# Head of the selective scan: two low parts moved to the sparse stage, input projections in a row, B's diagonals 1 to 3 on GpSimd

### Which function is being tuned?

```python
h = silu(x @ w_gate) * (x @ w_up)
h_sparse = keep_two_largest_of_four(abs(h), h)      # the sparse stage
x = x + h_sparse @ w_down

x = resid * rsqrt(mean(resid * resid) + eps) * norm_w   # the scan's stage
skip, x = x @ W_skip.T, x @ W_in.T
x = silu(causal_conv(x, conv_w) + conv_b)           # four taps
delta = softplus(x @ W_d1.T @ W_d2.T + b_d2)
Bt, Ct = x @ W_Bm.T, x @ W_Cm.T
def step(h, inp):                                   # 256 steps
    x_t, d_t, b_t, c_t = inp
    h = exp(d_t[:, :, None] * A) * h + (d_t * x_t)[:, :, None] * b_t[:, None, :]
    return h, einsum('ben,bn->be', h, c_t)
y = (ys + x * W_D) * silu(skip)
return resid + y @ W_out.T
```

### What does the change do?

- Of the experts' low parts, number 10 moves from the head of the scan's stage (VectorE) to behind the second gating of the sparse stage, and number 11 to the sparse stage's end.
- TensorE does the four input projections in a row, each signalled by itself, and then the four skip projections into another bank; ScalarE applies Silu to all of them in one instruction.
- VectorE copies z of tile 0 first and that of tile 1 only after the low part of tile 0; ScalarE takes the absolute value of tile 1 from the bank.
- B's diagonals 1 (VectorE before), 2 and 3 (GpSimd before) are all on GpSimd, behind the first low part; the product of tile 1 comes after the three. The transpose of tile 1 moves from behind the inputs of unit 2 to behind those of unit 3.
- The first unit's scans wait for one decay each, and the delta of tile 1 (`with_log(1)`) comes after them.
- `less_high` comes behind `sums`, and the warming matmuls change a little in number.

```diff
--- before.py
+++ after.py
@@ -1104,6 +1104,8 @@
                     eng.wait_ge(cleared, 1)
                 gated(u)
                 if u < 4:
+                    if u == 1:
+                        split.low(eng, "dve", 10)
                     if u:
                         wins(0, u)
                     else:
@@ -1128,6 +1130,7 @@
             for j in PLACES:
                 counted(FQ - 1, j)
                 keep(FQ - 1, j)
+            split.low(eng, "dve", 11)
 
         return (OUT, LN), o_ps, x_r
 
@@ -1156,7 +1159,7 @@
     with ExitStack() as ctx:
         sb, ps = tiles_of(ctx, nc)
         UNITS, NB, LAG, ND = KE * NQ, 6, 3, 3
-        TURN_AT, HIGH_AFTER, LESS_AT, LOW_AFTER = {2: 1, 5: 2, 9: 3}, {2: 1, 6: 2, 10: 3}, {3: 1, 6: 2, 10: 3}, {3: 1, 7: 2, 11: 3}
+        TURN_AT, HIGH_AFTER, LESS_AT, LOW_AFTER = {3: 1, 5: 2, 9: 3}, {2: 1, 6: 2, 10: 3}, {3: 1, 6: 2, 10: 3}, {3: 1, 7: 2, 11: 3}
         DX_AFTER = {1: 2, 5: 3}
         LAST_Q = (NQ - 1) * NN
         LOGS_AFTER = {2: 2, 4: 3}
@@ -1210,6 +1213,7 @@
         xnT1_r, z_act, mv5_r = sem("xnT1_r"), sem("z_kept_r"), sem("mean_var5_r")
         padded, in_ps, cin_r, pad_r, gt_r, first_r, tap_r, cv_r, x2_r = (
             sem(n) for n in ("padded", "in_ps", "conv_in_r", "carried_r", "gate_r", "first_tap_r", "tap_r", "conv_r", "x2_r"))
+        gate_ps = sem("gate_ps")
         d1_ps, d1_r, d2_ps, z_r, az_r, ez_r, lz_r, dl_r, dx_r = (
             sem(n) for n in ("d1_ps", "d1_r", "d2_ps", "z_r", "abs_r", "exp_r", "ln_r", "delta_r", "dx_r"))
         bc_r = nm.bc_kept
@@ -1270,12 +1274,11 @@
 
                 eng.wait_ge(cin_r, e + 2 if e else 1)
                 eng.tensor_scalar(cin[:, e, OWN, 0:KC - 1], cin[:, e, 0, P:], small.carry, None, ALU.mult).then_inc(pad_r, 1)
-            eng.wait_ge(bt_r, 1)
-            eng.wait_ge(diag_dve, 2)
-            diagonal(eng, 2).then_inc(diag_pool, 1)
+            eng.wait_ge(low_r, 1)
+            for q in (1, 2, 3):
+                diagonal(eng, q).then_inc(diag_pool, 1)
             eng.wait_ge(dl_r, 2)
             product(eng, 1).then_inc(dx_pool, 1)
-            diagonal(eng, 3).then_inc(diag_pool, 1)
             eng.wait_ge(c_in, 16)
             for k in range(UNITS - 1):
                 q = k % NQ
@@ -1310,25 +1313,37 @@
             for e in range(KE):
                 cols = slice(e * P, (e + 1) * P)
                 if e >= 3:
-                    eng.wait_ge(cin_r, e - 1)
-                    eng.wait_ge(gt_r, e - 2)
+                    eng.wait_ge(first_r, e - 2)
                 for k in range(KD):
                     if e == 0 and k == 1:
                         eng.wait_ge(xnT1_r, 1)
-                    eng.matmul(IN[e % 3][:, 0:S], w["m_in"][0][:, k, cols], nm.xnT[:, k, :], start=(k == 0), stop=(k == KD - 1))
+                    mm = eng.matmul(IN[e % 3][:, 0:S], w["m_in"][0][:, k, cols], nm.xnT[:, k, :], start=(k == 0), stop=(k == KD - 1))
+                mm.then_inc(in_ps, 1)
+            for e in range(KE):
                 for k in range(KD):
-                    mm = eng.matmul(IN[e % 3][:, S:S + P], w["m_skip"][0][:, k, cols], nm.xnT[:, k, OWN_T],
+                    mm = eng.matmul(TR[:, e * P:(e + 1) * P], w["m_skip"][0][:, k, e * P:(e + 1) * P], nm.xnT[:, k, OWN_T],
                                     start=(k == 0), stop=(k == KD - 1))
-                mm.then_inc(in_ps, 1)
+            mm.then_inc(gate_ps, 1)
             for name in ("m_d1", "m_bc", "m_d2"):
                 eng.wait_ge(w[name][1], 16)
-            for e in range(KE):
-                eng.wait_ge(x2_r, e + 1)
-                d1_mm = eng.matmul(D1, w["m_d1"][0][:, e, :], x2[:, e, :], start=(e == 0), stop=(e == KE - 1))
-                if e == KE - 1:
-                    d1_mm.then_inc(d1_ps, 1)
-                bc_mm = eng.matmul(BC[0:2 * NS, 0:S], w["m_bc"][0][:, e, :], x2[:, e, :], start=(e == 0), stop=(e == KE - 1))
-            bc_mm.then_inc(bc_ps, 1)
+
+            def to_delta(i):
+                e = i
+                eng.wait_ge(x2_r, i + 1)
+                return eng.matmul(D1, w["m_d1"][0][:, e, :], x2[:, e, :], start=(i == 0), stop=(i == KE - 1))
+
+            def to_bc(i):
+                e = i
+                return eng.matmul(BC[0:2 * NS, 0:S], w["m_bc"][0][:, e, :], x2[:, e, :], start=(i == 0), stop=(i == KE - 1))
+
+            to_delta(0)
+            to_bc(0)
+            to_delta(1)
+            to_bc(1)
+            to_delta(2)
+            to_bc(2)
+            to_delta(3).then_inc(d1_ps, 1)
+            to_bc(3).then_inc(bc_ps, 1)
 
             def z(e):
                 eng.matmul(Z[e], w["m_d2"][0][:, e * P:(e + 1) * P], d1[:, :], start=True, stop=True).then_inc(d2_ps, 1)
@@ -1362,13 +1377,16 @@
                 if k >= 2:
                     eng.wait_ge(h_r, k - 1)
                 if k == 0:
+                    eng.wait_ge(z_r, 1)
+                if k == 1:
+                    eng.wait_ge(z_act, 1)
+                if k == 0:
+                    eng.wait_ge(diag_dve, 1)
+                elif k < NQ:
+                    eng.wait_ge(diag_pool, k)
+                if k == 2:
                     eng.wait_ge(z_r, 2)
-                if k == 1:
                     eng.wait_ge(z_act, 2)
-                if k < 2:
-                    eng.wait_ge(diag_dve, k + 1)
-                elif k < NQ:
-                    eng.wait_ge(diag_pool, k - 1)
                 for a in range(2):
                     if q == 0:
                         eng.wait_ge((high_r, low_r)[a], e + 1)
@@ -1416,29 +1434,30 @@
             z(0)
             z(1)
             eng.wait_ge(b2_r, 1)
+            eng.wait_ge(gt_r, 1)
             for k in range(NBLK):
                 mm = eng.transpose(TR[:, k * NS:(k + 1) * NS], b_twice[:, k, :, :].rearrange("p g t -> p (g t)"),
                                    nm.ident[0:NS, 0:NS])
             mm.then_inc(bt_ps, 1)
             z(2)
             z(3)
-            nm.warm(eng, SPARE, 4)
+            nm.warm(eng, SPARE, 3)
             turn(0)
             eng.wait_ge(w["m_out"][1], 16)
-            nm.warm(eng, SPARE, 5)
+            nm.warm(eng, SPARE, 4)
             finished = [NQ * e + 2 * NQ for e in range(KE - 1)]
             turned_after = (13, 14, 16)
             for k in range(UNITS + LAG):
                 if k < UNITS:
                     inputs(k)
-                if k in LESS_AT:
-                    less_high(LESS_AT[k])
                 if k < LAG:
-                    nm.warm(eng, TR, (0, 3, 3)[k])
+                    nm.warm(eng, TR, (5, 3, 3)[k])
                 if k in TURN_AT:
                     turn(TURN_AT[k])
                 if k >= LAG:
                     sums(k - LAG)
+                if k in LESS_AT:
+                    less_high(LESS_AT[k])
                 if k in finished:
                     output(finished.index(k))
                 if k in turned_after:
@@ -1483,24 +1502,25 @@
                 if e:
                     eng.activation(cin[:, e, :, KC - 1:], rows, ACT.Copy).then_inc(cin_r, 1)
                 eng.activation(cv[:, e, :, :], rows, ACT.Copy, scale=small.conv_w[:, e * KC + KC - 1:(e + 1) * KC]).then_inc(first_r, 1)
-                eng.activation(gate[:, e, :], IN[e % 3][:, S:S + P], ACT.Silu).then_inc(gt_r, 1)
-                if e:
-                    convolved(e - 1)
-            convolved(KE - 1)
+                if e == 2:
+                    convolved(0)
+            convolved(1)
+            eng.wait_ge(gate_ps, 1)
+            eng.activation(gate[:, :, :], TR[:, :].rearrange("p (e t) -> p e t", e=KE), ACT.Silu).then_inc(gt_r, 1)
+            convolved(2)
+            convolved(3)
             eng.preload_act_table_set("natural_log_exp_and_others")
 
             def logs(e):
 
-                if e == 0:
-                    eng.wait_ge(d2_ps, 1)
-                elif e == 1:
-                    eng.wait_ge(z_r, 1)
+                if e < 2:
+                    eng.wait_ge(d2_ps, e + 1)
                 else:
                     eng.wait_ge(z_act, 2)
                 if e >= 2:
                     eng.wait_ge(dl_r, e - 1)
                 tile = az[:, e % 2, :]
-                if e == 0:
+                if e < 2:
                     eng.activation(tile, Z[e], ACT.Abs, bias=small.b_d2[:, e:e + 1]).then_inc(az_r, 1)
                 else:
                     eng.activation(tile, delta[:, e, :], ACT.Abs).then_inc(az_r, 1)
@@ -1521,7 +1541,7 @@
                 e, q = k // NQ, k % NQ
                 at = e * NS + q * NN + n
                 op = eng.activation(dec[:, k % ND, n, :], delta[:, e, :], ACT.Exp, scale=A[:, at:at + 1])
-                if n == NN - 1:
+                if k == 0 or n == NN - 1:
                     op.then_inc(dec_r, 1)
 
             def decays(k, states=range(NN)):
@@ -1581,8 +1601,6 @@
             eng.tensor_scalar(nm.xnT[:, 1, :], NORM_T[1][:, 0:S], small.norm_w[:, 1:2], None, ALU.mult).then_inc(xnT1_r, 1)
             eng.wait_ge(ln.xn_r, 1)
```

(17 more changed lines are left out.)

### What does the profiler show before the change?

The page is one execution under the profiler, slowest core; times in us unless marked ns, Lnnn a source line. Parts: engine busy times, 40 slices in busy tenths (PEclk is TensorE's granted clock), DMA queues, the critical chain, the costliest instruction groups (busy, mean ns, idle before and its releaser), DMA issues.

```text
span 191.5 us, 3693 instructions; the slowest of 8 cores (190.5 to 191.5 us)
## 1 busy us (share of the span) xinstructions
PE 177.0 (92%) x1315; PEld 156.2 (82%) x1315; DVE 151.3 (79%) x348; ACT 118.9 (62%) x258; POOL 65.1 (34%) x73
## 2 busy tenths in 40 slices
PE   7999999979889899999999899899999899999993
PEld 7888666557778699968946788899999698999993
DVE  1768679276969877978897999999999777999841
ACT  2464887993757635541478889997850069867330
POOL 4370356581210200003110399899995110000000
PEclk9999999999999999999999999999999999999999
DMA  6999999995000000000000600000515991000000
GB/s 143 244 328 322 315 327 330 348 329 207 2 0 3 0 0 0 3 0 0 2 0 2 216 7 2 3 2 0 179 71 187 285 298 57 0 3 0 0 0 27
DMA packets 5089, 20.31 MB, mean 106 GB/s; under 512 B 960, under 2 KB 1616, under 8 KB 3408
## 3 DMA queue, kind: packets, MB, share of 16 engines
q1 hardware_dynamic: 5072, 20.08, 33.2%
HBM read 19.94 MB, written 0.14 MB: 105 GB/s over the span
## 4 chain that ended last, share of the span: by engine, by line
PE 61%; DVE 23%; ACT 8%; issue 4%; POOL 2%; DVEq 0%; POOLq 0%; ACTq 0%
PE m_y L1391 6%; PE m_u L1376 5%; PE a_m L113 4%; ACT m_decay L1523 3%; DVE m_conv L1595 3%; PE a_m L438 2%; PE a_scoresT L426 2%; PE e_out L1762 2%; DVE s_won L1072 2%; PE e_turned L1803 2%; PE e_out L1764 2%; PE e_out L1763 2%; PE s_gate_up L1019 2%; PE e_gate L1764 2%; PE e_gate L1763 2%
## 5 line engine op out<-in xcount | busy, mean ns | idle before, releaser
L1646 DVE TENSOR_TENSOR_SCAN m_h<-m_decay,m_u 128x256 f32<-128x256 f32 x64 | 37.7, 662 | 0.8 <-ACT m_decay L1523 0.6
L1523 ACT ACTIVATE m_decay<-m_deltaT,m_A 128x256 f32<-128x256 f32 x64 | 26.9, 500 | 1.5 <-DVE m_h L1646 1.4
L221 DVE TENSOR_TENSOR experts_low<-experts,experts_high 128x768 fp32r<-128x768 f32 (+1 forms) x26 | 22.7, 900 | 0.0
L214 ACT ACTIVATE experts_high<-experts 128x768 fp32r<-128x768 f32 (+1 forms) x30 | 22.0, 795 | 0.0
L1376 PE MATMUL m_u<-m_b_diag,m_dxT 128*128 128x256 f32 x128 | 19.7, 296 | 1.5 <-ACT m_deltaT L1550 0.8
L1284 POOL TENSOR_TENSOR m_h<-m_h,m_C 128x512 f32<-128x512 f32 x15 | 19.0, 1286 | 2.6 <-DVE m_h L1646 2.6
L1376 PEld LDWEIGHTS m_u<-m_b_diag,m_dxT 128*128 128x128 f32 x128 | 16.5, 190 | 2.4 <-ACT m_deltaT L1550 1.0
L1391 PE MATMUL m_y<-m_h,identity 128*128 128x128 f32 x128 | 16.6, 275 | 0.0
L1391 PEld LDWEIGHTS m_y<-m_h,identity 128*128 128x128 f32 x128 | 15.6, 192 | 0.1
L1910 DVE SCALAR_TENSOR_TENSOR e_act<-e_up,e_share,e_silu 128x96 f32<-128x96 f32 (+2 forms) x34 | 8.9, 319 | 4.1 <-ACT e_silu L1847 2.3
L622 ACT ACTIVATE a_probsT<-a_scoresT 128x512 f32<-128x512 f32 x16 | 8.7, 595 | 3.4 <-PE a_scoresT L426 3.3
(11 more groups left out here) (392 smaller groups left out, 502.0 us busy)
## 6 DMA issues: line engine op xcount, KB each, us to landing
experts<-in_experts SPq DMA_DIRECT2D x9, 1152.0 KB, 15.5
f_gate<-in_f_gate SPq DMA_DIRECT2D x1, 1024.0 KB, 9.8
f_up<-in_f_up SPq DMA_DIRECT2D x1, 1024.0 KB, 12.7
f_down<-in_f_down SPq DMA_DIRECT2D x1, 1024.0 KB, 15.4
m_C<-c_scratch SPq DMA_DIRECT2D x1, 1024.0 KB, 6.1
wq<-in_wq SPq DMA_DIRECT2D x2, 256.0 KB, 4.3
wk<-in_wk SPq DMA_DIRECT2D x2, 256.0 KB, 5.4
m_in<-in_m_in SPq DMA_DIRECT2D x1, 512.0 KB, 16.0
```

What stands on the lines that cost most here:

```text
L214: eng.activation(high[:, at], whole[:, at], ACT.Copy).then_inc(self.high_r, 1)
L221: eng.tensor_tensor(low[:, at], whole[:, at], high[:, at].bitcast(F32), ALU.subtract).then_inc({"dve": self.low_dve_r, "pool": self.low_po ...
L1523: op = eng.activation(dec[:, k % ND, n, :], delta[:, e, :], ACT.Exp, scale=A[:, at:at + 1])
L1646: op = eng.tensor_tensor_scan(hb[k % NB][:, n, :], dec[:, k % ND, n, :], ins[:, n, :], 0.0, ALU.mult, ALU.add)
```

### How fast was the old version?

| | |
|---|---|
| median of 3 runs | 193.2 us (193.17 to 193.58) |
| the profiled execution | 193.29 us, span 191.5 us |
| spans of the cores | 190.5 to 191.5 us |
| granted TensorE clock | 0.998 to 1.0 on all cores |
| busy | TensorE 177.0 us (92%), VectorE 151.3 (79%), ScalarE 118.9 (62%), GpSimd 65.1 (34%) |
| the 64 scans (L1646) | 37.7 us, 662 ns each in the records |
| the sparse stage's last keep to the first scan | 85.03 to 108.70 us |
| first scan to the end of the last | 108.70 to 147.5 us |

### What was predicted before the run?

The prediction took dependent steps up to the first scan, then VectorE's 64 scans (37.7 us), as the limit; +0.6 - 0.45 - 0.35 + 1.5 = +1.3 us gave 194.4 us; it predicted 194.3 us, range 192.6 to 195.1.

### What happened to the run time?

The kernel needs nearly the same time, 0.39% more.

The changed kernel took 194.04 us, median of 4 runs (193.80 to 194.22), beside 193.19 us of the kernel before (193.09 to 193.58). The ratio is 1.0039, with a 95% interval of 1.0027 to 1.0052: slower by about 0.75 us. The granted clock was 0.998 to 1.0 on all cores in these runs.

The account below looks back on a forecast made before the run.

Parts of the forecast that it names:

- the first convolution input would come 0.45 us earlier: Head: the first convolution input no longer waits for the skip projection behind it, -0.45 us.
- the low parts taken out of the head give nothing there: Head: the low parts taken away ended before the convolution could start, so they give no gain.
- the two low parts cost the sparse stage 0.6 us: Sparse stage: two low parts of about 0.95 us each, moved there, cost together +0.6 us.
- The one behind the second gating: Sparse stage: this low part falls into a 0.48 us gap; about 0.45 us is pushed to the stage's end.
- The one at the end: Sparse stage: the low part put at its end falls into 0.79 us of waiting and costs 0.15 us.
- one copy of z less is worth 0.35 us: Head: one copy of z leaves the path before B's transposes, -0.35 us.
- the first scans would start about 0.9 us earlier still: Scan: without B's diagonal 1 ahead, first scans start about 0.9 us earlier; the gain is waited away from the fourth unit.
- product, transpose, high part and decays of unit 3 would be 1.5 us late: Scan: three diagonals on GpSimd ahead of the product delay ScalarE's high part; everything from the fourth unit on about +1.5 us.
- The product's end: Scan: GpSimd's product, behind three diagonals of 1.90 us each, ends near 114.45 where it ended at 111.78.

### Why was the prediction right in its direction and cause, and where its sizes were off?

**The main cause.** The change made the kernel 0.39% slower by the ratio of all runs (medians 194.04 and 193.19 us) because its part at the scan puts three diagonals of B, 5.81 us in all, on GpSimd in front of the product of tile 1, and that product's transpose behind the inputs of unit 3 on TensorE. ScalarE, which makes the decays in between, stood idle for 2.67 us instead of 0.69, and the scans of unit 3 waited for decays for 2.11 us instead of 0.47. Two runs show it from both sides. Without the part at the scan, the low parts and the input projections alone gave a ratio of 0.9975 (0.9964 to 0.9987); with it the ratio is 1.0039, so that part costs 0.64%, about 1.2 us. And with the diagonals left on GpSimd, but the product ahead of the third, the transpose behind the inputs of unit 2 and the subtracting matmul ahead of the sums, the ratio was 0.9978 (0.9968 to 0.9987). It is thus not that the diagonals are made on GpSimd, but the order of what stands behind them. The 1.0039 comes from another series than the other two ratios, each taken against the kernel before in its own series, with a granted clock of 0.997 to 1.0 in all three; the steps between them, 0.6%, are well over the intervals.

**Where the place of each thing matters.** Of the orders of these three that were tried on the changed kernel, only the one with all of them put back was faster than the kernel before; the subtracting matmul was never put back alone, nor with only one of the other two. The transpose alone gave nothing (1.0047), since the product still ended behind three diagonals. The product alone made it worse (1.0100), since its transpose stood behind inputs that now waited 1.70 us for the third diagonal. Product and transpose together brought unit 3 back to its old place (9.66 us after the low part of tile 0; 9.58 before, 11.58 with the change) and yet gave only 1.0021, because the subtracting matmul stood behind the sums of unit 0 and units 4 and 5 waited 0.93 and 0.38 us for their decays. In the changed kernel itself the subtracting matmul's place costs nothing that the trace shows: it ran from 115.77 to 116.25, and ScalarE took its result at 117.03, straight from the decays of unit 3. It became a wait only where the product stood ahead of the third diagonal, and the inputs of unit 3, and with them all that follows on TensorE, waited for that diagonal. That run was made where the granted clock was 0.98 to 0.99 and the one with all three back where it was 1.0; each ratio is against the kernel before on its own chip, but how much of the 0.43% between them goes by the chip was not measured.

**Step by step.** The prediction said 194.3 us.

- That the first convolution input would come 0.45 us earlier without the skip projection behind it: the first tap starts 0.44 us earlier, counted from the sum into X.
- That the low parts taken out of the head give nothing there: held as far as the runs show. In the kernel before they ended 0.70 us before the first tap, and with them moved alone the ratio was 1.0003, which is the sum of this step and the next.
- That the two low parts cost the sparse stage 0.6 us: this step failed. The stage grew by 0.10 us, in this trace and in that of the kernel with only the low parts and the input projections changed, and the run with the low parts alone excludes a net cost of 0.6. The one behind the second gating fills the 0.48 us in which VectorE waits for the absolute value. Its record is 0.95 us long, but the next instruction starts 0.87 us after it, and the comparison came 0.31 us later, counted from the first gating (2.65 us instead of 2.34). Between that comparison and the next gating there had been slack: their starts lay 0.54 us apart (71.41 and 71.95), with the change 0.34 (71.29 and 71.63). So only 0.11 us reached the rest of the stage, where the prediction let all of 0.45 pass. The one at the end was set down at 0.15 and cost nothing: the sum into X comes 1.22 us behind the start of the last keep, 1.21 before.
- That one copy of z less is worth 0.35 us: the stretch from the copy of the first projection to the low part of tile 0 became 0.25 us shorter.
- That the first scans would start about 0.9 us earlier still: 0.54. They start 1.53 us after the low part of tile 0 instead of 2.07. The second copy of z (0.48 us) now stands there in place of the diagonal, and VectorE waits another 0.45 us for TensorE's inputs of the first unit. The sum did not use this term.
- That product, transpose, high part and decays of unit 3 would be 1.5 us late behind the three diagonals: the mechanism held, the term was too small. From the low part of tile 0 to unit 3 the stretch grew by 2.00 us. The prediction let the transpose follow the product; the product ended at 113.40, but the inputs of unit 3 had been put in front of the transpose and waited for the scans of unit 1 until 112.79, so it started at 113.84. The wait that ended last was thus not the one that the prediction named; that one had ended 0.44 us before. The product's end agrees, 7.82 us after the start of tile 0's low part in the text of the prediction (114.45 - 106.63) and in the trace (113.40 - 105.58), but in part by luck: 107.32, three times 1.90 and 1.27 make 114.29 and not 114.45. In the trace GpSimd started 0.09 us behind the low part, and its third diagonal took 2.09 us instead of 1.90. The missing 0.5 us are the 0.44 between product and transpose and rounding.
- Left out: a part comes back later. From unit 3 to the last product behind the scans the changed kernel is 0.30 us quicker, and 0.11 us from there to the end. The kernel before has short waits of VectorE there (0.15 us ahead of unit 5, 0.18 ahead of unit 10, 0.52 ahead of the last gating), which with later scans are zero, zero and 0.38.

So 0.10 - 0.44 - 0.03 - 0.25 + 2.00 - 0.30 - 0.11 = +0.97 us in the traced cores, 0.75 us in the timed ratio, where +1.3 was summed and +1.1 forecast. (193.2 and 1.3 make 194.5; the prediction writes 194.4 for it and forecasts 194.3, and gives no reason for the difference.) The forecast came out close because an overrated cost (the low parts), an underrated one (unit 3) and an omission offset each other.

**Where the first scans' gain went.** They do start 0.54 us earlier. But units 3 to 5 are paced by ScalarE's row of high part, decays, low part, decays, logarithm and decays, which starts with tile 1's transpose. A VectorE diagonal less did not shorten that row. With all three places put back the kernel with the early scans (0.9978) is not faster than the one with B's diagonals and z in the old order (0.9975); the intervals overlap.

### What carries over to other kernels?

Before work is moved from a busy engine to an idle one, look at what stands behind it in the idle engine's queue, and follow that through every in-order queue to the engine that paces the loop. Here a move that let the first scans start 0.5 us sooner made unit 3's scans wait 1.6 us longer, by way of GpSimd, TensorE and ScalarE. If one instruction is put back and the time does not follow, look for the next wait of the same chain before the theory is given up: here a gain showed only once three places had been put back together.

### What did the runs show of the hardware that was not expected?

The second `with_log`, which makes the delta of tile 1 on VectorE with both tensors in SBUF, takes 0.42 us in the kernel before, where GpSimd is idle when it starts (108.37 to 108.79; GpSimd starts at 108.60). In the changed kernel it starts at 109.45, beside GpSimd's second diagonal, and takes 0.95 us; in the four other runs with this order it takes 0.95 or 0.96. Here is GpSimd in the kernel with all three places put back, with VectorE's instruction beside it:

```profile
106.84 3.77 POOL L1239 TENSOR_TENSOR m_b_diag<-block_diag,m_bT 128x1024 fp32r<-128x1024 f32 x2 [10.58 <-DVE m_dxT L1629]
110.97 1.29 POOL L1235 TENSOR_TENSOR m_dx<-m_deltaT,m_x2T 128x512 f32<-128x512 f32 x1 [0.36 <-DVE m_deltaT L1641]
...
109.93 0.95 DVE L1641 SCALAR_TENSOR_TENSOR m_deltaT<-m_deltaT,m_abs_z 128x256 f32<-128x256 f32 x1
```

It ends at 110.88, 0.27 us after the second diagonal (110.61). The scans beside the same diagonals, with one input in PSUM and one in SBUF, keep their pace: eight in 4.72 us, as before. In the changed kernel the third diagonal, which starts while the instruction is still running, is longer than the other two, 2.09 us beside 1.90. No run was made for this alone, so that the instruction waits for GpSimd is read from the coincidence. The Trainium skill, "SBUF — State Buffer", section "Who interferes with whom", says that a VectorE instruction with two SBUF inputs contends with a GpSimd instruction that reads SBUF, that one with at most one SBUF input, outside its two-port modes, does not, and that the pair of ports they share is an exclusive lock. By that rule, the traces agree on both kinds.

It is not free in the changed kernel. The instruction stands between the scans of units 0 and 1, and from there the chain that ended last goes on through the inputs of unit 3 to the transpose of tile 1. Without the 0.53 us more, those inputs would have ended sooner, and the transpose would have waited for GpSimd's product, which ended 0.44 us before it started. So up to about 0.4 us of the wait ahead of unit 3 goes by this, an estimate from these rows. With only the transpose put back behind the inputs of unit 2, which takes these inputs out of its way, unit 3 started 0.31 us sooner.
